# Routing chosen in two steps, the first batch's experts loaded first, late weights and adapter folds spread over batches 1 and 2

## The chip, the cores and the metric

One core of a Trainium2 chip runs the whole program. The metric is device time in microseconds (us) from start to end of one execution; lower is better. The core has five engines with their own instruction streams: TensorE (PE in the rows; PEld are its weight loads), VectorE (DVE), ScalarE (ACT), GpSimd (POOL) and SyncE (SP), which issues most DMA transfers. Each engine runs its stream strictly in program order and waits on semaphores.

## The reference, cut to what matters

A batch of 16 sequences x (256 tokens, width 256) goes through a mixture of experts, attention, an LSTM and an adapter layer:

```python
agg = concat([x.mean(1), head_proprio(x).mean(1), wrist_proprio(x).mean(1)], -1)
logits = (agg @ gate_w + gate_b) * (1 + scale(cond)) + shift(cond)   # 4 experts
w, i = top_k(softmax(logits), 2);  w = w / (w.sum(-1) + 1e-8)        # 2 experts per sequence
moe = sum_e w[e] * mask[e] * (gelu(x @ ew1[e] + eb1[e]) @ ew2[e] + eb2[e])
moe = moe + gelu(x @ sw1 + sb1) @ sw2 + sb2                          # the shared expert
x = x + attention(moe)              # 16 heads, rotary, softmax, projection
h = lstm(x, Wx, Wh), starting from cond                              # 256 steps
idx = argmin_b(loss(mean(h), mean(h*h), mu, sigma))                  # one sequence per adapter
out = x + h @ base_W + base_b + adapters(h; down, up, conv, idx)
```

An adapter's up and conv weights are multiplied once, ahead of use ("fold"): conv @ up, with the bias row conv @ up_b + conv_b + base_b.

## The kernel before

**Precision by splitting.** A float32 operand of TensorE is split into two float16 parts, hi and lo; a product takes three matmuls (hi hi, lo hi, hi lo). For weights, ScalarE writes hi (`cast`, line 971) and VectorE writes lo (`cut`, line 1159). Weights come in chunks of up to 1 MiB through four staging slots (`SLOTS`, line 154: two halves of the end of `hist`, two of `xw`); a chunk may be loaded when the chunk four places earlier is cut (`free`, line 470).

**Setup (lines 457 to 504, 916 to 920, 1116 to 1131, 1501 to 1522).** SyncE loads the shared expert, all of x in four sums chunks and all four experts. Each expert is split into `wsel` (two buffers, so experts 2 and 3 wait until 0 and 1 are stored) and stored as a float16 block of 2 MiB in the DRAM tensor `expert_blocks` (`scratch`). VectorE sums x over tokens, TensorE multiplies by the gate weights (`routing`, line 682), VectorE chooses two experts for each sequence (`choose`, `gate_table`) and TensorE spreads the table to all partitions. TensorE also does the shared expert's matmuls of batch 0. Then SyncE waits for all stores and the index (lines 491 to 494) and loads batch 0's two expert blocks back.

**The batch loop.** `phases` (line 390) emits one iteration per batch b; 0 to 2 are unrolled, the rest is a loop and an unrolled end. An iteration has 48 half-steps h: 16 for the shared expert (j = 0), 16 for each chosen expert (j = 1, 2); within 16, eight first-layer halves, then eight second-layer halves, six matmuls each. The tables `PE_AT`, `ACT_AT`, `DVE_AT` (lines 321 to 359) say which other work each engine puts at which half-step: attention of batch b-1 (from iteration 1), projection, LSTM and residual of batches b-2 and b-3 (from iterations 2 and 3). GE is the gelu of a hidden group on ScalarE, HL its lo part on VectorE, YE the result of an expert on ScalarE, AC its weighted sum on VectorE, CA the attention input, CX the split of the next x, EX the exponentials, MX the maxima. WH and WL are cast and cut of a late weight; FD and FO are a fold's matmuls on TensorE and its split on VectorE. Expert blocks are loaded by `expert_load` (line 496) when the buffer's last result (s_y) is out.

What sets the order: every engine's own program; for weights also SyncE's order and the four slots. In iteration 0 the eight folds stand at half-steps 18 to 32, and qkv and projection weights are split at its end; wx, wh, base and down weights are split in iteration 1 (half-steps 18 to 30). SyncE there issues (lines 545 to 567):

```python
expert_load(0, 0); expert_load(0, 1)
for i in range(QKV, QKV + 4): load_chunk(i)     # qkv, proj, wx, wh
x_load(1); adapter_load(0..7)                   # fold weights, 3 buffers
expert_load(1, 0); expert_load(1, 1); x_load(2)
load_chunk(base), load_chunk(down)
expert_load(2, 0)
```

## Time and profile before

| | us |
|---|---|
| median of 3 runs (1655.81 to 1662.82) | 1662.78 |
| the profiled execution | 1661.98 |
| its span, first to last instruction | 1660.2 |
| TensorE busy | 1297.1 (78%) |
| VectorE busy | 1034.1 (62%) |
| ScalarE busy | 918.6 (55%) |
| first expert matmul of batch 0 | 88.96 |
| start of iteration 1, 2, 3 | 140.36, 203.00, 276.15 |

Times of the trace are counted from the first instruction. A row of the order of time gives the start, the duration, the engine, the line, the operation with what it writes and reads, a count where several are merged, and in brackets how long the engine was idle before it and what released it. PEclk is TensorE's granted clock as a share of 2.4 GHz.

### The profile page before, as it was taken

To read this page: it belongs to the slowest core of one execution; us is meant where nothing else is said; L and a number is where in the kernel's file an instruction comes from. 1 tells how busy PE (TensorE), PEld (TensorE's weight loads), DVE (VectorE), ACT (ScalarE), POOL (GpSimd) and SP (SyncE) were. 2 spreads that over 40 slices of the span, in tenths; PEclk is the share of its full clock that TensorE was granted. 3 is DMA by queue.
4 is the path that set the end of the run, shared out by engine and by line. 5 is a ranking of instruction groups with operands and counts; after the bars stand their busy time and mean duration, and the time that the engine had idled before them with its cause. 6 is when DMAs were issued, how large, how long until landed. Compare 5 with 4: busy or idle time off the path is not lost.

```text
span 1660.2 us, 46252 instructions
## 1 busy us (share of the span) xinstructions
PE 1297.1 (78%) x17856; PEld 960.2 (58%) x17856; DVE 1034.1 (62%) x3142; ACT 918.6 (55%) x2132; POOL 11.4 (1%) x18
## 2 busy tenths in 40 slices
PE   3048898889798987888798879897889898765457
PEld 2036576767566665766576657675666666544334
DVE  7436556667576765767567657675767666654554
ACT  5216776666556665666566656665575666433211
POOL 2000000000000000000000000000000000000000
PEclk9579999999999999999999999999999999765655
DMA  8863222222222222121112122122212120010024
GB/s 281 295 234 134 103 64 73 58 77 61 73 65 72 66 71 67 59 78 59 28 57 79 55 73 66 72 66 73 66 59 78 66 65 15 14 52 15 8 78 131
DMA packets 114784, 132.93 MB, mean 80 GB/s; under 512 B 76646, under 2 KB 100841, under 8 KB 109163
## 3 DMA queue, kind: packets, MB, share of 16 engines
q1 hardware_dynamic: 114540, 129.68, 24.3%
q8 instruction: 153, 2.51, 0.6%
q14 instruction: 91, 0.75, 0.1%
HBM read 107.10 MB, written 22.57 MB: 78 GB/s over the span
## 4 chain that ended last, share of the span: by engine, by line
PE 43%; DVE 22%; issue 10%; ACT 10%; DVEq 1%; SPq 0%; ACTq 0%; DMA 0%
PE bank L662 7%; PE bank L676 6%; PE bank L859 5%; PE bank L871 5%; PE bank L876 4%; PE bank L804 3%; DVE mneg L1363 3%; DVE hh L1292 2%; PE bank L754 2%; PE bank L711 2%; DVE pre L1427 2%; DVE pre L1429 2%; ACT probs L1042 2%; DVE prod L1433 2%; ACT hh L992 2%
## 5 line engine op out<-in xcount | busy, mean ns | idle before, releaser
L662 PE MATMUL bank<-xs,wsel 128*128 128x256 f16 x1536 | 206.4, 275 | 45.3 <-issue 36.6
L1077 ACT ACTIVATE gates<-pre 128x128 f32<-128x128 f32 x256 | 80.3, 314 | 267.6 <-DVE pre L1429 266.1
L871 PE MATMUL bank<-hs,lstm_w 128*128 128x16 f16 x4096 | 143.7, 170 | 83.9 <-DVE hs L1440 51.6
L676 PE MATMUL bank<-hh,wsel 128*128 128x256 f16 x1536 | 203.2, 275 | 0.0
L871 PEld LDWEIGHTS bank<-hs,lstm_w 128*128 128x128 f16 x4096 | 132.8, 97 | 116.1 <-DVE hs L1440 68.2
L1427 DVE TENSOR_TENSOR pre<-bank,xw 128x128 f32<-128x128 f32 x256 | 74.1, 289 | 193.4 <-PE bank L876 190.4
L1363 DVE TENSOR_REDUCE mneg<-bank 128x2 f32<-128x512 f32 x256 | 168.6, 686 | 38.1 <-PE bank L769 38.1
L662 PEld LDWEIGHTS bank<-xs,wsel 128*128 128x128 f16 x1536 | 136.5, 98 | 82.3 <-issue 54.0
L1042 ACT ACTIVATE probs<-bank 128x512 f32<-128x512 f32 x256 | 140.4, 592 | 62.0 <-PE bank L804 52.9
L1292 DVE TENSOR_TENSOR hh<-sq,hh 128x512 f16<-128x512 f32 x192 | 131.9, 688 | 67.0 <-ACT hh L992 66.8
L676 PEld LDWEIGHTS bank<-hh,wsel 128*128 128x128 f16 x1536 | 137.6, 98 | 37.8 <-issue 22.4
L992 ACT ACTIVATE sq<-bank,wsel 128x256 f32<-128x256 f32 x256 | 121.4, 474 | 46.9 <-PE bank L662 46.7
L876 PE MATMUL bank<-hs,lstm_w 128*128 128x32 f16 x4096 | 142.6, 178 | 0.0
L662 PE MATMUL bank<-xs,wshared 128*128 128x256 f16 x768 | 107.9, 289 | 24.4 <-POOL xs L635 14.5
L1081 ACT ACTIVATE tanc<-gates 128x32 f32<-128x32 f32 x256 | 58.3, 228 | 118.0 <-DVE gates L1436 117.7
L876 PEld LDWEIGHTS bank<-hs,lstm_w 128*128 128x128 f16 x4096 | 121.6, 97 | 0.0
L992 ACT ACTIVATE hh<-bank,wsel 128x256 f16<-128x256 f32 x256 | 121.2, 473 | 0.0
L1440 DVE SCALAR_TENSOR_TENSOR hs<-gates,tanc 128x32 f16<-128x32 f32 x256 | 48.3, 189 | 97.4 <-ACT tanc L1081 97.4
L676 PE MATMUL bank<-hh,wshared 128*128 128x256 f16 x768 | 100.8, 276 | 4.8 <-DVE hh L1292 4.8
L859 PE MATMUL bank<-x,lstm_w 128*128 128x256 f16 x768 | 99.1, 282 | 3.7 <-DVE x L1402 3.7
L662 PEld LDWEIGHTS bank<-xs,wshared 128*128 128x128 f16 x768 | 72.0, 103 | 49.1 <-issue 24.3
L804 PE MATMUL bank<-probs,vp 128*32 128x256 f32 x1024 | 73.9, 409 | 25.6 <-ACT probs L1042 25.6
(199 smaller groups left out, 2042.8 us busy)
## 6 DMA issues: line engine op xcount, KB each, us to landing
wsel<-expert_blocks SPq DMA_DIRECT2D x32, 2053.0 KB, 8.0
expert_blocks<-wsel SPq DMA_DIRECT2D x8, 1024.0 KB, 9.8
xt<-in_xT SPq DMA_DIRECT2D x16, 256.0 KB, 2.7
xw<-in_ew SPq DMA_DIRECT2D x4, 1024.0 KB, 9.5
hist<-in_ew SPq DMA_DIRECT2D x4, 1024.0 KB, 8.4
xr<-in_xL SPq DMA_DIRECT2D x16, 256.0 KB, 2.8
mixed<-an SPq DMA_DIRECT2D x16, 256.0 KB, 2.1
an<-mixed SPq DMA_DIRECT2D x256, 16.0 KB, 1.9
```

The source lines that it names most:

```text
L662: ins = mm(bank[:, second * T:(second + 1) * T], w1[wp][:, c, ch * P:(ch + 1) * P], xs[:, xp, c, :], start=(second == 0 and k == 0 and c = ...
L676: ins = mm(y_bank[:, m * T:(m + 1) * T], w2[wp][:, ch, m * P:(m + 1) * P], hh[:, hp, ch, :], start=(ch == 0 and k == 0 and m == 0), stop=( ...
L804: ins = mm(bD[32 * j:32 * j + 32, (q % 2) * T:(q % 2 + 1) * T], vp[:, k, 4 * q + j, :], probs[:, (4 * q + j) % RING, k, :], start=(k == 0) ...
L859: ins = mm(bank[:, m * T:(m + 1) * T], wl[0][wp][:, cc, g * P:(g + 1) * P], x2[:, par, xp, cc, :], start=(m == 0 and n == 0 and cc == 0), ...
L871: mm(hb[:, g, 0:B], wl[1][1][:, cc, g * P:(g + 1) * P], last[:, 0, cc, prev, :], start=(g == 0 and cc == 0), stop=False, skip_group_check= ...
L876: ins = mm(hb[:, g, :].rearrange("p (n b) -> p n b", n=2), wl[1][0][:, cc, g * P:(g + 1) * P], last[:, :, cc, prev, :], start=False, stop= ...
L992: ins = A(dst, l1_bank[g % 2][:, m * T:(m + 1) * T], ACT.Gelu_apprx_tanh, bias=bias[:, 2 * g + m:2 * g + m + 1], scale=UN)
L1042: A(probs[:, h % RING, :, :], (bA, bB, bC)[h % 3][:].rearrange("p (k q) -> p k q", k=KC), ACT.Exp).then_inc(s_exp, 1)
L1077: A(gates[:, 0:GC], pre[:], ACT.Tanh, scale=UN / 2).then_inc(s_sig, 1)
L1292: V.tensor_tensor(lo, sq[:, g % 2, :].rearrange("p (m t) -> p m t", m=2), hi, ALU.subtract).then_inc(s_hs, 1)
L1363: V.tensor_reduce(mneg[:, :, h:h + 1], (bA, bB)[h % 2][:].rearrange("p (t k) -> p t k", t=TT), AX.X, ALU.max, negate=True).then_inc(s_mx, 1)
L1427: V.tensor_tensor(pre[:], hb[:, :, 0:B], xw[:, xp, :, s, :], ALU.add).then_inc(s_pa, 1)
```

## The change

- The routing runs twice (`ROUTES`): first on sums of batches 0 to 3 only (`EARLY_B`), then, at half-steps 23 to 44 of iteration 1, on all (steps SX, GI, RG, LO, RX, CH, GT, RT, GC).
- The first routing gives batch 0's two experts and, as the other two, the order of all four (`idx_first`). SyncE reads it and loads the experts in this order. The first two are split into `wsel` and used from there by batch 0; the others are split into the places of `lstm_w`, `probs`, `x2` and `hs`. Each part is stored to `expert_blocks` as it is cut; batch 1 is the first that loads blocks.
- The casts and cuts of the second chosen expert and of the other two stand in iteration 0 (half-steps 18 to 45), those of qkv, proj, wx, wh, base and down in iteration 1, as are the loads of the other three sums.
- Folds move to the end of iteration 1 (one) and iteration 2 (seven). Their weights come three adapters at a time through the slots, and the bias row is a third matmul (`fold_sel`, `fold_bias`) in place of four VectorE operations.
- Six small constants are issued by ScalarE; the setup's VectorE constants are cut in three (CN); GpSimd splits batch 0's x ahead of most of its fills.

```diff
@@ chunks
-        for src, (hi, lo) in zip((d["sw1"], d["sw2"]), block_parts(wshared)):
-            chunks.append((rows(src), hi, lo, None, WSCALE))
-        SUMS = range(len(chunks), len(chunks) + 4)
...
+        expert_parts = [block_parts(wsel[:, 0, :]), block_parts(wsel[:, 1, :]), block_parts(lstm_space),
+                        [(probs16[:, 0:W], probs16[:, W:2 * W]),
+                         (x2[:].rearrange("p m n c t -> p (m n c t)"), hs[:].rearrange("p m n c t b -> p (m n c t b)"))]]
+
+        chunks.append((sum_rows(0), None, None, None))
         for src, (hi, lo) in zip((d["sw1"], d["sw2"]), block_parts(wshared)):
...
+        for k in range(E):
+            for name, (hi, lo) in zip(("ew1", "ew2"), expert_parts[k]):
+                chunks.append((name, hi, lo, WSCALE))
@@ step tables
-        for e in range(EF):
-            PE_AT.setdefault(18 + 2 * e, []).append(("FD", e, 0))
-            DVE_AT.setdefault(19 + 2 * e, []).append(("FO", e, 0))
-        for n, (h, it) in enumerate(((43, 0), (45, 0), (18, 1), (22, 1), (28, 1), (30, 1))):
-            ACT_AT.setdefault(h, []).append(("WH", QKV + n, it))
-            DVE_AT.setdefault(h + 1, []).append(("WL", QKV + n, it))
+        for e, (h, it) in enumerate(((45, 1), (0, 2), (2, 2), (4, 2), (6, 2), (9, 2), (12, 2), (15, 2))):
+            PE_AT.setdefault(h, []).append(("FD", e, it))
+            DVE_AT.setdefault(h + 1, []).append(("FO", e, it))
+        for n, h, it in ((EXPERTS[2], 18, 0), (EXPERTS[3], 22, 0), (EXPERTS[4], 27, 0), (EXPERTS[5], 32, 0),
+                         (EXPERTS[6], 40, 0), (EXPERTS[7], 44, 0), (QKV, 0, 1), (PROJ, 8, 1), (LSTM_CHUNKS[0], 17, 1),
+                         (LSTM_CHUNKS[1], 20, 1), (BASE, 30, 1), (DOWN, 33, 1)):
+            ACT_AT.setdefault(h, []).append(("WH", n, it))
+            DVE_AT.setdefault(h + 1, []).append(("WL", n, it))
+        for n, h in ((SUMS[1], 23), (SUMS[2], 25), (SUMS[3], 27)):
+            DVE_AT.setdefault(h, []).append(("SX", n, 1))
+        for n, h, it in ((0, 35, 0), (1, 46, 0), (2, 13, 1)):
+            DVE_AT.setdefault(h, []).append(("CN", n, it))
+        DVE_AT[28].append(("GI", 1, 1))
+        PE_AT[29].append(("RG", 1, 1))
+        DVE_AT.setdefault(31, []).append(("LO", 1, 1))
+        ACT_AT[32].append(("RX", 1, 1))
+        DVE_AT.setdefault(40, []).append(("CH", 0, 1))
+        DVE_AT.setdefault(41, []).append(("CH", 1, 1))
+        DVE_AT.setdefault(42, []).append(("GT", 1, 1))
+        PE_AT[43].append(("RT", 1, 1))
+        DVE_AT[44].append(("GC", 1, 1))
@@ SyncE
+            x_load(0)
             load_chunk(0)
             load_chunk(1)
...
+            sp.wait_ge(s_first, 1)
+            first = [sp.value_load(idx_first[0:1, k:k + 1], min_val=0, max_val=E - 1) for k in range(2)]
+            p = EXPERTS[0]
+            load_chunk(p, first[0])
+            load_next(p + 1, first[0])
+            load_next(p + 2, first[1])
...
+            load_next(p + 3, first[1])
+            for dst, src in consts[4:]:
+                sp.dma_start(dst, src).then_inc(s_const, 16)
+            x_load(1)
+            sp.wait_ge(s_first, 2)
...
+            for n in range(2, 4):
+                for m in range(2):
+                    load_next(p + 2 * n + m, first[n])
+                    store_part(p + 2 * n + m - 4, first[n - 2])
+            load_next(QKV)
+            store_part(p + 4, first[2])
+            load_next(PROJ)
+            for i in range(p + 5, p + 8):
+                store_part(i, first[(i - p) // 2])
+
+            for k in range(E):
+                sp.wait_ge(s_blk[k], 64)
...
             expert_load(1, 0)
-
+            for i in LSTM_CHUNKS:
+                load_next(i)
             transfers(True, False, False, False, 1)
+            for i in SUMS[1:]:
+                load_next(i)
             x_load(2)
...
+            load_next(BASE)
+            expert_load(2, 0)
+            load_next(DOWN)
+            for i in range(FOLD0, NCH):
                 free(i - len(SLOTS))
...
+            x_load(3)
+            late_x_load(0)
+            mix(0)
+            expert_load(2, 1)
             sp.wait_ge(s_cd, 2 * EF)
...
+            sp.wait_ge(s_idx, 2)
+            expert_load(3, 0)
             sp.wait_ge(s_rd, 16)
-            transfers(True, True, True, False, 2)
@@ TensorE
                         if j >= 1 and g == 0:
+                            if isinstance(b, int) and b == 0:
+                                pe.wait_ge(s_lo, EXPERTS[2 * j - 2] + 1)
                             pe.wait_ge(s_wsel[j - 1], 16 * b + 16)
...
-                m = mm(h_bank[0:R + 1, 0:D], w[:, c, 0:R + 1], w[:, c, R + 1:], start=(c == 0),
-                           stop=(c == KC - 1))
-                m.then_inc(s_cp, 1)
+                    mm(h_bank[0:R + 1, 0:D], up[:, c, :], conv[:, c, :], start=(c == 0), stop=False,
+                       skip_group_check=True)
+                mm(h_bank[0:R + 1, 0:D], fold_sel[:, e, :], fold_bias, start=False, stop=True,
+                   skip_group_check=True).then_inc(s_cp, 1)
...
+            choice(0)
             pe.wait_ge(s_lo, 2)
             for h in range(2 * HC):
                 moe(h, 0)
-            routing()
+                if h == HC - 1:
+                    spread(0)
@@ ScalarE
+            for dst, src in early_consts:
+                act.dma_start(dst, src).then_inc(s_cond, 16)
+            act.wait_ge(s_cond, 16 * len(early_consts))
+            A(small[:, 256:288], small[:, 0:32], ACT.Exp, scale=-1.0).then_inc(s_ga, 1)
             cast(1)
...
+            choice_exp(0)
+            cast(2)
+            act.wait_ge(s_early, 16)
             for g in range(GROUPS):
+                if g == GROUPS - 1:
+                    cast(EXPERTS[0])
                 for i in range(4):
                     moe(("GE", 0, g, i), 0)
...
+            cast(EXPERTS[1])
             moe(("YE", 0), 0)
@@ VectorE
+            gate_inputs(0)
             cut(1)
...
+            logits(0)
+            choose(0, 0)
+            choose(1, 0)
+            first_two()
+            other_two()
+            cut(2)
+            gate_table(0)
+            for g in range(GROUPS):
+                if g == GROUPS - 1:
+                    cut(EXPERTS[0])
+                moe(("HL", 0, g), 0)
+                if g == 1:
+                    gate_copies(0)
             cut(EXPERTS[1])
```

## Rows read from the trace of the kernel before

**Rows 1.** Busy time by stage: stretch, length, busy us (x records), clock, DMA share, GB/s.

```profile
36.00:88.96 52.96, 0.80 (x3) 0.53 (x4) 23.80 (x51) 12.12 (x10) 0.00 (x0) 0.51 0.85 301
88.96:140.36 51.40, 33.55 (x225) 24.30 (x225) 24.72 (x54) 16.33 (x37) 0.00 (x0) 0.84 0.55 188
140.36:203.00 62.64, 52.64 (x479) 34.95 (x476) 35.73 (x64) 45.52 (x89) 0.00 (x0) 0.97 0.33 117
203.00:276.15 73.15, 66.21 (x826) 48.48 (x825) 42.83 (x118) 51.76 (x115) 0.00 (x0) 1.00 0.24 75
```

**Rows 2.** Order of time in the setup, ScalarE and VectorE (start, duration, then as described).

```profile
6.03 1.91 ACT L977 ACTIVATE wshared<-hist 128x2048 f16<-128x2048 f32 x1 [4.03 <-DMA hist<-in_sw]
13.24 4.71 DVE L1173 TENSOR_REDUCE small<-xw 128x8 f32<-128x680 f32 x6
16.45 0.23 ACT L1119 ACTIVATE small<-small 128x32 f32<-128x32 f32 x1 [5.52 <-DMA rev<-in_rev]
17.99 0.47 ACT L992 ACTIVATE sq<-bank,wshared 128x256 f32<-128x256 f32 x1
...
19.08 0.48 ACT L992 ACTIVATE hh<-bank,wshared 128x256 f16<-128x256 f32 x1
...
33.21 0.17 DVE L1202 TENSOR_SCALAR small<-small 128x32 f32<-128x32 f32 x1
...
34.92 0.20 DVE L1211 TENSOR_SCALAR small<-small 128x64 f32<-128x64 f32 x1
35.15 2.29 DVE L1163 SCALAR_TENSOR_TENSOR wsel<-xw,wsel 128x2048 f16<-128x2048 f32 x1
...
40.48 0.14 DVE L1233 RECIPROCAL route<-route 16x1 f32<-16x1 f32 x1
...
41.96 0.15 DVE L1241 SCALAR_TENSOR_TENSOR route<-route 16x4 f32<-16x4 f32 x1
...
47.60 0.14 DVE L1246 TENSOR_TENSOR route<-route 16x1 f32<-16x1 f32 x1
...
50.29 1.20 DVE L1260 TENSOR_SCALAR table<-ident,route 16x16 f32<-16x16 f32 x8
```

**Rows 3.** Order of time of SyncE's DMA issues.

```profile
80.64 1.95 SPq L502 DMA_DIRECT2D wsel<-expert_blocks  x2
...
186.43 0.35 SPq L502 DMA_DIRECT2D wsel<-expert_blocks  x1
```

**Rows 4.** DMA issues by line: count, KB each, median us from issue to landing.

```profile
wsel<-expert_blocks SPq DMA_DIRECT2D x32, 2053.0 KB, 8.0
expert_blocks<-wsel SPq DMA_DIRECT2D x8, 1024.0 KB, 9.8
...
xw<-in_ew SPq DMA_DIRECT2D x4, 1024.0 KB, 9.5
...
xw<-in_downT SPq DMA_DIRECT2D x1, 512.0 KB, 9.6
```

**Rows 5.** Order of time of TensorE: first chosen-expert matmuls of iteration 1.

```profile
160.33 1.48 PE L662 MATMUL bank<-xs,wsel 128*128 128x256 f16 x12
```

**Rows 6.** Order of time of VectorE and ScalarE in iteration 1.

```profile
142.94 0.69 DVE L1311 TENSOR_TENSOR cs<-acc,cs 128x512 f16<-128x512 f32 x1
...
184.82 0.86 ACT L1008 ACTIVATE yb<-bank,wsel 128x256 f32<-128x256 f32 x2
...
187.00 0.47 ACT L992 ACTIVATE sq<-bank,wsel 128x256 f32<-128x256 f32 x1
```

**Rows 7.** Order of time of TensorE: two folds in a row in iteration 0.

```profile
112.17 1.05 PE L703 MATMUL bank<-qT 128*65 128x256 f32 x4 [0.97 <-DVE hist L1282]
...
115.50 1.05 PE L703 MATMUL bank<-oT 128*65 128x256 f32 x4 [0.97 <-DVE hist L1282]
```

**Rows 8.** TensorE in stretches of 2 us: busy, granted clock, DMA share, GB/s.

```profile
28.00:30.00 2.00, 2.00 (x11) 0.50 0.00 0
...
124.00:126.00 2.00, 0.96 (x7) 1.00 0.46 131
```

More of the change, by code:

```diff
@@ L185, in mixer_kernel @@
-        chunks.append((rows(d["wh"]), wlo[0], wlo[1], None, WSCALE / 2))
-        chunks.append((rows(d["baseT"]), base_w[:, 0, :], base_w[:, 1, :], None, WSCALE / 2))
-        chunks.append((d["downT"], adapt[:, :, 0:KC * R], adapt[:, :, KC * R:2 * KC * R], None, WSCALE / 2))
+        chunks.append((rows(d["wx"]), whi[0], whi[1], WSCALE))
+        chunks.append((rows(d["wh"]), wlo[0], wlo[1], WSCALE / 2))
+        SUMS = [0] + [len(chunks) + n for n in range(3)]
+        for n in range(1, B // EARLY_B):
+            chunks.append((sum_rows(n), None, None, None))
@@ L188, in mixer_kernel @@
+        BASE = len(chunks)
+        chunks.append((rows(d["baseT"]), base_w[:, 0, :], base_w[:, 1, :], WSCALE / 2))
+        DOWN = len(chunks)
+        chunks.append((d["downT"], adapt[:, :, 0:KC * R], adapt[:, :, KC * R:2 * KC * R], WSCALE / 2))
+        NCUT = len(chunks)
+        FOLD0 = len(chunks)
+        for e in range(0, EF, 3):
+            chunks.append((None, None, None, None))
         NCH = len(chunks)
-        hi_count = [sum(n not in SUMS for n in range(i + 1)) for i in range(NCH)]
+        hi_count = [sum(n not in SUMS for n in range(i + 1)) for i in range(NCUT)]
@@ L212, in mixer_kernel @@
         s_lo = sem("s_lo")
-        s_blk = [sem("s_blk0"), sem("s_blk1")]
+        s_blk = [sem(f"s_blk{k}") for k in range(E)]
         s_bias = sem("s_bias")
@@ L473, in free, with load_next @@
                 sp.wait_ge(s_lo, i + 1)
[L475 to L482 removed]
+            def load_next(i, e=None):
@@ L1206, in gate_inputs @@
+            def gate_inputs(n):
+                if n == 0:
+                    link(V.memset(sums[:], 0.0))
+                    sum_x(SUMS[0])
+                    dve.wait_ge(s_ga, 1)
+                    link(V.tensor_scalar(small[:, 256:288], small[:, 256:288], 1.0, None, ALU.add))
+                    link(V.reciprocal(small[:, 256:288], small[:, 256:288]))
+                    link(V.tensor_tensor(small[:, 32:64], small[:, 0:32], small[:, 256:288], ALU.mult))
                 hp = T - LH
+                dve.wait_ge(s_lo, SUMS[-1 if n else 0] + 1)
```

371 lines of the change are left out of this document (187 added, 184 removed).

## The prediction

> **What bounds the kernel now.** I read the busy table by stage first. Call the run up to the first expert matmul the setup, and the unrolled iterations of the batch loop 0, 1 and 2. TensorE has 0.8 us of work in the 53 us from 36.0 to 88.96, 33.6 of 51.4 us in iteration 0, 52.6 of 62.6 in iteration 1 and 66.2 of 73.2 in iteration 2 [rows 1]. So the setup is bound by what stands ahead of TensorE, iteration 2 by TensorE itself, and iteration 1 lies between. The order of time then shows how the setup is spent: the routing index is complete at about 53 (its table ends at 51.5) [rows 2], yet SyncE issues the first expert load at 80.64 [rows 3], because it first waits until all four experts are loaded, split and stored. The DMA window of that stretch is 0.85 full [rows 1], so it is paced by 16 MiB of loads and stores. From iteration 3 on nothing differs, so I only ask when iteration 2 ends: 276.15 now [rows 1].
>
> **Setup after the change.** The first MiB, issued first of all, has landed when its cast starts at 6.03 [rows 2], some 5.3 us after its issue, and 2 MiB take 8.0 [rows 4], so I use 3 us per further MiB. The order is now x of batch 0 (0.25 MiB), x of batches 0 to 3, sw1, sw2: landed at about 6.6, 9.5 and 12.5 for the last three. The sums of four batches are half of the six reduces, 2.4 us [rows 2]: 9.0. Gate inputs, eight operations from 33.21 to 35.1 [rows 2], 1.9: 11; routing product about 0.9: 12. Meanwhile sw1 is cast (1.9) and cut (2.3) [rows 2]: 13.7, and only then, in VectorE's order, come the logits (five operations at the 0.2 us pitch of the choice, whose first eight run from 40.48 to 42.1 [rows 2]), the exponential 0.4, the choice 1.6 + 1.0 and the index 0.3: 18.0. SyncE reads a register and issues 0.8 after a release (the result of 184.82 + 0.86 is followed by the load at 186.43 [rows 3, 6]), so the loads of the chosen pair leave at 19.2 and land at 24.5, 27.5, 30.5 and 33.7.
>
> The unknown is the six small constants, now issued by ScalarE. In the trace the last of seven lands at 16.4 [rows 2], behind big loads. Lower end, an estimate: issued by 5, landed within the 4 us that remain until the sums end, no delay. Upper end: behind 3.25 MiB again, at about 14, which moves the start by 5 us. I take the lower end, because they no longer sit behind these loads in SyncE's order, and keep 5 us for the range. The Trainium skill, "DMA: Bandwidth & Descriptors", section on queues, rings and completion order, says that a DMA engine takes turns between the queues of the issuing engines; by it the constants cost 0 here, otherwise 5 us; no run so far has two queues, so the trace doesn't show it.
>
> VectorE goes on: other two (1.3), cut of sw2 (2.3), the gate table (47.60 to 51.5, 3.9 [rows 2]): 25.5, all ahead of the first hidden-layer difference. ScalarE's third gelu group waits for that: 26.2, ends 27.7 (four gelus take 1.45: 17.99 to 19.1 are the starts of first and fourth [rows 2]). Then come the cast of the first chosen w1 (29.6), its cut beside the last gelu group (31.9), the last difference (32.6) and TensorE's last two halves, 0.7 us each (12 matmuls in 1.48 [rows 5]): expert matmuls start at **34** instead of 88.96.
>
> **Iteration 0.** ScalarE has 32 gelus (11.7), six casts (11.5) and one result (0.85), 24 us; VectorE has six cuts (13.8), eight differences (5.2), constants (2.4), the sum and the x split (2.1), 23.5 us. They hand to each other in a fixed order. Written out it gives: cast of the second w1 to 38.0, its cut to 40.3; the third gelu group waits for VectorE until 41.0; cast, cut, gelus, ending with the first expert's last half at 49.5; casts to 52.2; the differences of the second expert wait behind a cut and the constants until 57.8; last casts to 65.3; x split at 66.8. That is 9 us of waits beside the 24. Landing doesn't bind: a slot's next load leaves when it is cut, and under load takes 9.5 us [rows 4], while each cast is 10 us or more behind that issue. TensorE's clock fell to 0.50 in the window after a pause (28 to 30) and was 1.00 where it worked about half the time (124 to 126) [rows 8]; I add 1 us. Iteration 1 starts at **68** instead of 140.36: **72.4 us gained**.
>
> **Iteration 1, given back.** Edits in order:
> - After the x split VectorE still has the last cut (2.3), constants (1.5), the sum (1.0), the qkv cut (1.75) and the attention input (1.15): this input ends 7.5 us after the start, instead of 3.3 (142.94 + 0.69 [rows 6] against 140.36 [rows 1]). TensorE's QK and the first difference wait: **+4.2**, and the proj cut in the rotary chain +0.7.
> - Expert 1's load waits for the last store. Last cut 70.3, store 5 to 9.8 [rows 4], load 8.0: 85 to 90. The matmuls that want it come 20 us after the start (160.33 [rows 5]), now 25: 93. Hidden, with 3 to 8 us of margin; if that goes, it is paid one for one.
> - Three x sums (7.2) and gate inputs (1.1) lie in VectorE's free time behind gelus (35.7 us busy of 62.6 [rows 1]); what is queued behind them are differences that TensorE needs 3 us later. The second routing product is about 1 us on TensorE: **+1.0**.
> - downT. SyncE's order is now baseT, expert load of batch 2, downT. That expert load waits for expert 1's result of batch 1, and ScalarE's next instruction but one behind this result is the cast of downT. So the cast waits for a 2 MiB load and downT's own landing: the result ends at 185.7 before; issue +0.8, downT +0.5, then about 9: the trace has 9.6 for downT behind an expert load [rows 4]. Cast 1.1, table load 1.3, so the next gelu comes 12.7 after the result instead of 1.3 (187.00 [rows 6]): **+11.4**; bounds 8 (half of the tail absorbed) and 13. Behind it stand ScalarE's gelus, VectorE's cut and its maxima, and TensorE for all of them.
> - The second choice: choice 2.6 and table 3.9 on VectorE before TensorE's spread (0.9), all in program order near the end of the iteration; behind the table VectorE has the x split, and TensorE its last scores and values. VectorE has pauses there, but TensorE's spread is due before them and waits 4 us: TensorE loses 5, and the first fold 1.7: **+6.7**, bounds 3 and 9.
>
> Sum +24.0: iteration 1 takes 86.6 and ends at 154.6 instead of 203.0.
>
> **Iteration 2.** Seven folds move in. One fold's four matmul records take 1.05 us, and its two halves and waits repeat every 3.3 us (112.17 to 115.50 [rows 7]), 1.9 more than the halves. A third product (bias rows) adds about 0.4. So 1.5 to 2.3 each, 10.5 to 16 in all; some pauses of this stage (7 us in all [rows 1]) take a part: I take **+11**, near the lower end since more work now lies between folds. Iteration 2 ends at 238.8 instead of 276.15.
>
> **Sum.** -72.4 + 24.0 + 11 = -37.4. On the profiled span of 1660.2: 1622.8; with the 1.8 us that this execution has outside its span (1661.98), 1624.6, so **1625**. The profiled execution lies 0.8 us under the median 1662.78, which I leave out.
>
> **Rivals.**
> - *Late and dear* (0.16): constants late (+5), folds at 16 (+5), margin on the store gone (+4), tail at 9 (+2): **1641**. For: all are upper ends of rows; against: they are independent.
> - *Cheap* (0.11): stall 8, tail 3, folds 7 by filling pauses: 1625 - 3.4 - 3.7 - 4 = **1614**. For: TensorE pauses 10 of 62.6 us in iteration 1 [rows 1]; against: every engine runs in program order, so few pauses lie where the new work does.
> - *Given back* (0.06): the queue order makes two more casts wait as downT does (wx behind batch 1's expert load, the late x sums behind another), 2 x 15: **1655**. Against: both should land 3 to 5 us early by the 3 us per MiB.
> - *Slower* (0.05): iterations 0 and 1 now consist of short matmul bursts between waits for cuts and casts, and TensorE stays at its 1.2 GHz level as in the window 28 to 30 [rows 8]. Then its work of 24 us (32 halves) + 52.6 [rows 1] doubles; of the pauses of both stages (9 + 34 by the sum above) perhaps 25 take some of it up: +52, **1677**. It decides from 45 us of added matmul time, that is, if the lower level holds for over half of both stages. Against: 1.00 was granted at about half busy [rows 8]. The Trainium skill, "TensorE: Matmul & The Clock Gate", on oscillation, says that bursts between waits can each start cold; it would make this rival true, and the trace agrees only after the longer pauses.
>
> **How the numbers follow.** Forecast 0.62. The range leaves out the two last rivals and some of both edges: 1609 to 1648 (the cheap case less 5; the dear one with 7 for waits that I didn't see). Within 0.5% of 1662.8 (8 us, about what a measurement can tell from no change) lies 'given back': 0.06; slower 0.05; faster 0.89.
>
> **What would show it.** First expert matmul at about 34 and iteration 1's shared matmuls at 68; ScalarE idle some 9 to 10 us before the cast of downT; VectorE's second gate table ahead of a TensorE pause of 4 to 5 us; iteration 2 at about 84 us with seven fold groups; iterations from 3 on unchanged to 1%. I am wrong if the setup still ends past 60, if ScalarE waits for chosen experts in iteration 0, or if the granted clock there is mostly 0.5.

## The result

| | before | after |
|---|---|---|
| median of these runs, us | 1659.3 (1651.9 to 1662.8) | **1617.2** (1616.5 to 1618.3) |
| profiled execution, its span, us | 1661.98, 1660.2 | 1617.32, 1615.5 |
| ratio of the medians | | **0.9736**, 95% interval 0.9704 to 0.9767 |

The change makes the kernel 2.6% faster. The prediction was 1625 with a range of 1609 to 1648: the sign and the range hold, the centre was 7.8 us too slow.

The first view of the changed kernel is busy time by stage (stretch, length, busy us and records of TensorE, its weight loads, VectorE, ScalarE and GpSimd, granted clock, DMA share, GB/s). The stages are cut at the same matmuls as in [rows 1]: the four lines are the end of the setup, then iterations 0, 1 and 2.

```profile
14.88:34.67 19.79, 15.65 (x99) 11.29 (x100) 15.61 (x58) 13.13 (x22) 0.00 (x0) 0.91 0.68 227
34.67:67.71 33.04, 23.62 (x194) 19.17 (x192) 22.16 (x26) 24.49 (x42) 0.00 (x0) 0.95 1.02 359
67.71:154.04 86.33, 60.21 (x502) 37.83 (x500) 58.33 (x136) 47.56 (x93) 0.00 (x0) 0.84 0.55 205
154.04:236.17 82.13, 77.94 (x869) 54.12 (x867) 48.54 (x132) 51.88 (x115) 0.00 (x0) 0.98 0.26 85
```

| the stage ends at, us | before [rows 1] | predicted | after |
|---|---|---|---|
| setup (first expert matmul) | 88.96 | 34 | 34.67 |
| iteration 0 | 140.36 | 68 | 67.71 |
| iteration 1 | 203.00 | 154.6 | 154.04 |
| iteration 2 | 276.15 | 238.8 | 236.17 |
| from there to the end of the span | 1384.1 | 1384 | 1379.3 |

The DMA share tells the story in one column: the loads and stores of the experts, which filled 0.85 of the DMA while TensorE stood still [rows 1], now fill all of it (1.02) beside 23.6 us of TensorE's work in iteration 0. What comes back is iteration 1 (86.3 us instead of 62.6) and iteration 2 (82.1 instead of 73.2).

The order of time shows the setup: ScalarE's exponential on the gate inputs, released by the last of the six constants; VectorE's index; SyncE's first load of a chosen expert; the first expert matmul. These answer to [rows 2, 3].

```profile
10.32 0.23 ACT L1208 ACTIVATE small<-small 128x32 f32<-128x32 f32 x1 [4.55 <-DMA ident<-in_ident]
...
18.86 0.16 DVE L1350 TENSOR_SCALAR idx_first<-route 1x2 int32<-1x2 f32 x1
...
20.59 0.41 SPq L494 DMA_DIRECT2D xw<-in_ew  x1
...
34.67 2.78 PE L727 MATMUL bank<-xs,wsel 128*128 128x256 f16 x24
```

The same view of iteration 1 has all its new waits (start, duration, what it is, idle time before it and who ended that). They answer to [rows 5, 6].

```profile
74.84 2.74 PE L789 MATMUL bank<-qkv_w,cs 128*128 128x512 f16 x6 [2.37 <-DVE cs L1426]
...
78.05 0.83 PE L727 MATMUL bank<-xs,wshared 128*128 128x256 f16 x6
...
113.08 0.46 PE L755 MATMUL bank<-gw,small 128*16 128x4 f32 x12 [1.20 <-DVE small L1316]
...
117.99 0.35 SPq L562 DMA_DIRECT2D wsel<-expert_blocks  x1
118.44 0.37 SPq L494 DMA_DIRECT2D xw<-in_downT  x1
...
127.41 1.06 ACT L1058 ACTIVATE hist<-xw 128x1024 f16<-128x1024 f32 x1 [9.92 <-DMA xw<-in_downT]
...
131.89 1.46 PE L727 MATMUL bank<-xs,wsel 128*128 128x256 f16 x6 [11.14 <-ACT hh L1073]
...
145.43 0.79 PE L767 MATMUL bank<-table,ones 16*128 16x128 f32 x2 [3.15 <-DVE table L1379]
146.16 2.74 PE L743 MATMUL bank<-hh,wsel 128*128 128x256 f16 x12
```

The reader is to see four things. QK starts 7.1 us into the iteration because VectorE's attention input `cs` is late. The second routing product costs a wait of 1.2. The cast of downT waits 9.92 us, for a transfer issued behind the expert load of line 562, and TensorE then waits 11.14 for the gelus behind that cast. The spread of the second gate table waits 3.15 for VectorE, and the twelve matmuls behind it run at half the pace (2.74 instead of 1.48).

In iteration 2 the folds look like this, against [rows 7]: one fold's matmuls (lines 780 and 782) and the half of the shared expert that follows them.

```profile
154.71 1.03 PE L780 MATMUL bank<-hist 128*65 128x256 f32 x4
155.66 0.64 PE L782 MATMUL bank<-hs_f 9*65 9x256 f32 x2
156.24 0.83 PE L727 MATMUL bank<-xs,wshared 128*128 128x256 f16 x6
```

One fold takes 1.53 us (154.71 to 156.24), and TensorE waits neither ahead of it nor behind it.

### The profile page after: what moved, and what is told of

It reads as the page before. It is cut to its first block, busy times and chain, and to the rows that moved or that the text cites. A ratio compares the mean times of both kernels' runs of the same rounds, so it can differ in the third digit from the quotient of the medians.

```text
span 1615.5 us, 46420 instructions
## 1 busy us (share of the span) xinstructions
PE 1314.2 (81%) x17890; PEld 965.6 (60%) x17890; DVE 1033.7 (64%) x3178; ACT 918.0 (57%) x2132; POOL 9.2 (1%) x18
## 4 chain that ended last, share of the span: by engine, by line
PE 47%; DVE 22%; issue 10%; ACT 10%; DVEq 1%; ACTq 0%; SPq 0%; DMA 0%
PE bank L727 8%; PE bank L743 7%; PE bank L939 5%; PE bank L951 5%; PE bank L956 4%; PE bank L884 4%; DVE mneg L1478 3%; PE bank L789 3%; DVE hh L1407 2%; PE bank L834 2%; DVE pre L1542 2%; DVE pre L1544 2%; ACT probs L1123 2%; DVE prod L1548 2%; PE bank L915 2%
## 5 line engine op out<-in xcount | busy, mean ns | idle before, releaser
L743 PE MATMUL bank<-hh,wsel 128*128 128x256 f16 x1536 | 216.2, 287 | 5.7 <-DVE hh L1407 5.7
L1478 DVE TENSOR_REDUCE mneg<-bank 128x2 f32<-128x512 f32 x256 | 168.6, 686 | 34.5 <-PE bank L849 34.3
L743 PEld LDWEIGHTS bank<-hh,wsel 128*128 128x128 f16 x1536 | 142.9, 102 | 49.3 <-issue 25.2
L727 PE MATMUL bank<-xs,wshared 128*128 128x256 f16 x768 | 108.2, 289 | 11.7 <-ACT hh L1073 10.1
```

The source lines that it names most:

```text
L727: ins = mm(bank[:, second * T:(second + 1) * T], w1[wp][:, c, ch * P:(ch + 1) * P], xs[:, xp, c, :], start=(second == 0 and k == 0 and c = ...
L743: ins = mm(y_bank[:, m * T:(m + 1) * T], w2[wp][:, ch, m * P:(m + 1) * P], hh[:, hp, ch, :], start=(ch == 0 and k == 0 and m == 0), stop=( ...
L1478: V.tensor_reduce(mneg[:, :, h:h + 1], (bA, bB)[h % 2][:].rearrange("p (t k) -> p t k", t=TT), AX.X, ALU.max, negate=True).then_inc(s_mx, 1)
```

## The experiments

Executions of one kernel differ here by several us: the changed kernel's 13 executions, over three runs, lie between 1612.5 and 1623.1 with a median of 1617.3, and the kernel before has 40 between 1651.9 and 1664.1 with a median of 1657.1. So an edit worth under 5 us is judged first by the length of its stage in the trace, and by the median only beside that. e1 to e3 ran beside e0_again, and e9 and e10 beside e8_after_5; e4 to e7 and e11 had only the kernel before beside them. This table has the starts of the stages in every trace; "rest" is the stretch from the start of iteration 3 to the end of the span, whose instructions no edit touches.

| kernel | first expert matmul | it. 1 | it. 2 | it. 3 | rest | span | median |
|---|---|---|---|---|---|---|---|
| changed kernel | 34.67 | 67.71 | 154.04 | 236.17 | 1379.3 | 1615.5 | 1617.2 |
| e0_again (the same) | 34.75 | 67.78 | 154.68 | 236.76 | 1382.2 | 1619.0 | 1616.5 |
| e8_after_5 (the same) | 35.68 | 70.38 | 156.25 | 237.84 | 1376.0 | 1613.8 | 1619.5 |
| e1_down_first | 34.77 | 67.84 | **143.66** | 225.76 | 1379.3 | 1605.1 | 1607.3 |
| e2_split_first | 34.88 | **81.50** | 164.15 | 246.24 | 1379.3 | 1625.5 | 1629.5 |
| e3_spread_late | 34.69 | 68.95 | **152.78** | 235.18 | 1371.7 | 1606.9 | 1617.3 |
| e9_spread_late_5 | 34.56 | 67.61 | **149.83** | 232.23 | 1371.8 | 1604.0 | 1614.9 |
| e4_fold_part | 35.00 | 68.05 | 155.54 | **232.44** | 1381.7 | 1614.1 | 1611.3 |
| e5_consts_sp | **38.74** | 71.79 | 159.30 | 242.16 | 1372.7 | 1614.9 | 1615.0 |
| e10_consts_sp_5 | **38.61** | 71.65 | 160.72 | 242.32 | 1365.2 | 1607.5 | 1609.7 |
| e6_table_late | **33.68** | 69.06 | 154.89 | 236.49 | 1375.6 | 1612.1 | 1613.9 |
| e7_all | 32.86 | 66.84 | **136.47** | 219.81 | 1379.7 | 1599.5 | 1602.4 |
| e11_all_sp | 36.54 | 71.91 | 143.42 | 225.49 | 1376.2 | 1601.7 | 1599.7 |

My theory was the prediction's own: the setup's gain comes from moving the load and split of six experts beside TensorE's work; of what is given back, the wait for downT is the largest piece; then come the second choice's spread and the folds. The rivals deny one piece each: that what waits there would only wait for something else.

### The changed kernel once more

> The changed kernel once more, unedited, as the base for small differences. Every theory: 1617 us, within 1.5 us; first expert matmul at 34.7, iterations 1, 2 and 3 starting at 67.7, 154.0 and 236.2.

Measured 1616.5 (1612.5 to 1620.8), with the stages as expected to 0.7 us. It is the standard for e1 to e3.

### downT ahead of the expert load

```
-            expert_load(2, 0)
             load_next(DOWN)
+            expert_load(2, 0)
```

> SyncE issues the load of downT ahead of batch 2's expert load instead of behind it. Queue theory (the cast of downT waits only for that order): ScalarE's 9.9 us in front of this cast are gone, iteration 2 starts at 144 instead of 154, total 1607. Rival 'hidden anyway' (the wait covers another one, say the second choice or the fold weights, which then shows): the pause moves to VectorE's second table or to the first fold and the total stays above 1612. Slower is excluded unless the expert load of batch 2, now 0.4 us later, is late for iteration 2, which has 20 us to spare.

Measured **1607.3** (1605.3 to 1611.0). The rows are SyncE's issue of downT, ScalarE's cast of it, the matmuls that waited 11.14 before, and the first matmuls of iteration 2; then the DMA issues of downT in both kernels (count, KB, median us from issue to landing), which answer to [rows 4].

```profile
106.15 0.34 SPq L494 DMA_DIRECT2D xw<-in_downT  x1
...
117.38 1.04 ACT L1058 ACTIVATE hist<-xw 128x1024 f16<-128x1024 f32 x1
...
121.85 1.15 PE L727 MATMUL bank<-xs,wsel 128*128 128x256 f16 x6 [1.12 <-ACT hh L1073]
...
143.66 0.83 PE L727 MATMUL bank<-xs,wshared 128*128 128x256 f16 x6
```

```profile
xw<-in_downT SPq DMA_DIRECT2D x1, 512.0 KB, 3.5
```

```profile
xw<-in_downT SPq DMA_DIRECT2D x1, 512.0 KB, 8.9
```

The cast follows ScalarE's routing exponential without a wait, TensorE's wait shrinks from 11.14 to 1.12, and iteration 1 takes 75.8 us instead of 86.3. These 10.5 us reach the end: the span is 10.4 shorter than the changed kernel's, and the median 9.2 less than that of e0_again beside it. Nothing else was late behind this wait: the spread of the second table waits as long as before (3.21 instead of 3.15). What the 512 KB cost is their place: alone they land in 3.5 us, behind the 2 MiB in 8.9, and the issue itself goes out 12 us earlier when it doesn't stand behind a load that waits for a buffer.

### All splits ahead of iteration 0

```
-        for n, h, it in ((EXPERTS[2], 18, 0), ... (EXPERTS[7], 44, 0), (QKV, 0, 1),
+        for n, h, it in ((QKV, 0, 1),
...
+            for i in EXPERTS[2:]:
+                cast(i)
             phases(act, emit)
...
-            cut(EXPERTS[1])
+            for i in EXPERTS[1:]:
+                cut(i)
```

> All eight expert chunks are cast and cut ahead of the batch loop again, in the order of the first choice; batch 0's experts are still used where they are split. So the early choice stays and only the spreading of the splits over iteration 0 is undone. Theory (about half of the 72 us came from the early choice and use in place, the rest from splits lying beside matmuls): the last cut ends at about 62, iteration 0 then takes 22 us, iteration 1 starts at 83 instead of 67.7, total 1632 (1629 to 1636). Rival 'transfers set the pace of iteration 0 in any order' (its transfer share is 1.02): iteration 1 starts where the last chunk has landed plus 10 us, within 3 us of 67.7, total under 1621.

Measured **1629.5** (1627.3 to 1631.7), 13.0 slower than e0_again. The rows are ScalarE's casts in iteration 0 and the matmuls behind them.

```profile
45.87 1.91 ACT L1057 ACTIVATE lstm_w<-hist 128x2048 f16<-128x2048 f32 x1 [4.01 <-DMA hist<-in_ew]
51.74 1.91 ACT L1057 ACTIVATE probs<-hist 128x2048 f16<-128x2048 f32 x1 [3.96 <-DMA hist<-in_ew]
57.46 1.91 ACT L1057 ACTIVATE x<-xw 128x2048 f16<-128x2048 f32 x1 [3.81 <-DMA xw<-in_ew]
...
60.88 4.38 PE L726 MATMUL bank<-xs,wsel 128*128 128x256 f16 x24 [23.22 <-ACT hh L1072]
...
81.50 2.78 PE L726 MATMUL bank<-xs,wshared 128*128 128x256 f16 x24
```

Put ahead of the gelus, three of the casts wait some 4 us each for a load, and TensorE waits 23.22 for the first gelus. In the changed kernel no cast of iteration 0 waits for a DMA: the loads land under the gelus between them. So the order (split between the phases, not ahead of them) is worth 13.8 us at the start of iteration 1, as the theory says, and the rival falls. Of that 3.7 come back in iteration 1, whose attention input is ready sooner here (its length is 82.7 instead of 86.3).

### The second choice's spread later

```
-        for e, (h, it) in enumerate(((45, 1), (0, 2), ...
+        for e, (h, it) in enumerate(((47, 1), (0, 2), ...
-            DVE_AT.setdefault(h + 1, []).append(("FO", e, it))
+            DVE_AT.setdefault(min(h + 1, 47), []).append(("FO", e, it))
-        PE_AT[43].append(("RT", 1, 1))
+        PE_AT[46].append(("RT", 1, 1))
```

> TensorE's spread of the second table moves from half-step 43 to 46 of iteration 1 and the first fold from 45 to 47. Theory (TensorE waits in program order for VectorE's table): its 3.2 us wait and the slow matmuls behind it shrink, iteration 2 starts at 150 to 151, total 1613.5. Rival 'VectorE or ScalarE is what is late there': total within 1 us of the unedited kernel.

Measured 1617.3 (1608.7 to 1618.0), though iteration 1 took 83.8 us in its trace instead of 86.3 and the span, of the quickest of its five executions, was 1606.9. By the median the rival had won, by the trace the theory. So it ran again, with more executions and the unedited kernel beside it:

> The late spread of the second choice once more, with more executions. Its first trace showed the matmuls' wait for the gate table gone (the stretch from the last projections to iteration 2 was 13.9 us instead of 18.2), yet the median stood at 1617.3. If stage gains carry to the end: 4.3 below the changed kernel of this call, 1612 to 1612.5. If the unchanged iterations give back what the early ones save (a clock that is granted by what went before): within 1.5 of the changed kernel.

> The changed kernel once more, with more executions, as the standard for the two runs beside it. 1616.5 by either theory, give or take 1.5.

Measured 1614.9 (1605.8 to 1621.3) against 1619.5 (1615.6 to 1623.1) for the unedited kernel: 4.6 lower, as the theory expects, but both above the totals expected (1612 to 1612.5, and 1616.5 give or take 1.5). TensorE at the spread, in the trace of e9_spread_late_5:

```profile
143.24 1.48 PE L743 MATMUL bank<-hh,wsel 128*128 128x256 f16 x12
...
146.74 0.48 PE L767 MATMUL bank<-table,ones 16*128 16x128 f32 x2
...
149.83 0.83 PE L727 MATMUL bank<-xs,wshared 128*128 128x256 f16 x6
```

The wait of 3.15 is gone, and the matmuls that ran for 2.74 behind it take 1.48. Iteration 1 takes 82.2 us instead of 86.3, 85.9 and 86.9 in the three traces of the unedited kernel: 3.7 to 4.7 gained. The first trace of the edit had gained less (83.8) because it reached the cast of downT 1.8 us later, behind matmuls at the lower clock; from that cast to iteration 2 the two traces of the edit take 22.3 and 22.5 us, the three without it 26.1 to 26.6. All 11 executions of this edit have a median of 1615.2, 2.1 below the 13 of the unedited kernel, and the two sets overlap. The wait and its removal are shown by the traces; that the whole of it reaches the end is not shown by the times.

### Folds without their product

```
-                for c in range(KC):
-                    mm(h_bank[0:R + 1, 0:D], up[:, c, :], conv[:, c, :], start=(c == 0), ...
+                if e == 0:
+                    (the same two matmul loops)
                 mm(h_bank[0:R + 1, 0:D], fold_sel[:, e, :], fold_bias, start=(e > 0), stop=True, ...
```

> The seven folds of iteration 2 leave out the product of up and conv weights and keep only the matmul of the bias rows, with the split and all waits; the adapters' folded weights are therefore without that product. It takes 7 x 0.97 us of matmuls from TensorE. Theory (TensorE is the bound of iteration 2, so each us of a fold is paid): iteration 2 is 6 to 7 us shorter (75.5 instead of 82.1), total 1610.5. Rival 'folds are half hidden in pauses': 2 to 4 us, total 1613 to 1615.

Measured 1611.3 (1597.6 to 1615.9). TensorE in iteration 2:

```profile
155.54 0.83 PE L727 MATMUL bank<-xs,wshared 128*128 128x256 f16 x6
156.30 0.64 PE L783 MATMUL bank<-hs_f 9*65 9x256 f32 x2
156.87 0.83 PE L727 MATMUL bank<-xs,wshared 128*128 128x256 f16 x6
```

Only the bias rows (0.57 from start to start) are left between the halves. Iteration 2 takes 76.9 us instead of 82.1. Seven products of 0.96 (1.53 less 0.57) lie in it, 6.7 us, and 5.2 of them come back: the folds are work on TensorE's path, of which pauses take up 1.5. That lies between the theory (6 to 7) and the rival (2 to 4): most of a fold is paid, not all of it. The times, which spread over 18 us, can't tell the two apart.

### The constants on SyncE's queue

```
             load_chunk(2)
+            for dst, src in early_consts:
+                sp.dma_start(dst, src).then_inc(s_cond, 16)
...
-            for dst, src in early_consts:
-                act.dma_start(dst, src).then_inc(s_cond, 16)
```

> The six small constants are issued by SyncE behind the three big loads, as before the change, instead of by ScalarE. Theory (on the same queue they land behind 3.25 MiB): the exponential on them starts at 13 to 14 instead of 10.3 and the first expert matmul comes 3 to 4 us later; total 1620.5. Rival 'the queue of the issuing engine makes no difference': exponential at 10 to 11, total 1617.

Measured 1615.0 (1605.4 to 1616.8). The rows are the last issue of a constant in the changed kernel; then, in this run, SyncE's first and last issue of one and ScalarE's exponential.

```profile
3.56 0.90 ACTq L1206 DMA_DIRECT2D ident<-in_ident  x1
```

```profile
3.36 3.23 SPq L522 DMA_DIRECT2D small<-in_condT  x1
...
8.60 0.42 SPq L522 DMA_DIRECT2D ident<-in_ident  x1
...
13.93 0.23 ACT L1208 ACTIVATE small<-small 128x32 f32<-128x32 f32 x1 [11.93 <-DMA ident<-in_ident]
```

The exponential moves from 10.32 to 13.93, as expected, and the first expert matmul from 34.67 to 38.74. So the two places of issue differ by 4.1 us at that point. The theory puts this on the queue, but the edit moves two things. The first constant, issued at 3.36, takes 9.0 us here, against 6.7 for the one that ScalarE issued at 3.56; and SyncE issues the last one 5.0 us later than ScalarE does (8.60), and that one lands after only 5.3. No run separates the queue from the later issue. Yet the median is no later. It ran again beside the unedited kernel:

> The six constants issued by SyncE behind the chunks, once more, with more executions. Its first trace had the exponential at 13.9 instead of 10.3 and the first expert's matmul at 38.7 instead of 34.7, yet the median stood at 1615.0. If stage losses carry to the end: 4 above the changed kernel of this call, 1620.5. If the later iterations take it back: within 1.5 of it.

Measured **1609.7** (1607.2 to 1610.9), 9.8 *below* the unedited kernel, with the first expert matmul at 38.61 and iteration 3 at 242.32, 4.5 to 6.2 later than in the three traces without the edit. Both expectations fail. The loss in the early stages is in both traces; a larger gain lies in the rest (1372.7 and 1365.2 us against 1376.0 to 1382.2), where no instruction differs. The two traces of the late spread have quick rests too (1371.7 and 1371.8), so that isn't peculiar to this edit. The last section comes back to it.

### Batch 0's table behind the expert's cuts

```
-            gate_table(0)
             for g in range(GROUPS):
                 if g == GROUPS - 1:
                     cut(EXPERTS[0])
                 moe(("HL", 0, g), 0)
-                if g == 1:
-                    gate_copies(0)
             cut(EXPERTS[1])
+            gate_table(0)
+            gate_copies(0)
```

TensorE's spread moves with it, behind the first projections of the first expert.

> VectorE makes the first gate table behind the cuts of the first chosen expert instead of ahead of the first hidden-layer difference, and TensorE spreads it in iteration 0. Theory A (VectorE's and ScalarE's chain of cuts and casts paces iteration 0, not the start of its matmuls): the first expert matmul comes 2 us earlier, but the table then stands in front of the next cut; iteration 1 starts within 0.7 us of 67.7, total 1616 to 1617.5. Theory B (the start sets the end): iteration 1 starts 2 us earlier, total 1615.

Measured 1613.9 (1609.4 to 1614.6). TensorE in iteration 0:

```profile
33.68 2.93 PE L727 MATMUL bank<-xs,wsel 128*128 128x256 f16 x24
...
47.13 4.46 PE L743 MATMUL bank<-hh,wsel 128*128 128x256 f16 x24 [2.78 <-DVE hh L1407]
```

The expert matmuls start 1.0 earlier, but iteration 1 starts at 69.06, later than either expectation, while the median lies below theory A's range. The second row says why iteration 1 is late: that group of 24 matmuls took 4.46 instead of 2.79, at the lower clock level, and the unedited kernel loses the same 1.7 us there in one of its traces (e8_after_5, last section). Less that, iteration 1 would start at 67.4: 0.3 of the 1.0 us come through, which is near theory A (the end of iteration 0 is set by VectorE and ScalarE handing splits to each other, not by its front). The next experiment has the same edit without such a loss: its expert matmuls start 1.8 earlier (32.86), and iteration 1 0.9 earlier (66.84). So a part of an earlier front comes through, less than theory B says; how large a part is not settled.

### All of it together

The edits of e1, e3 and e6, and the second group of small constants, which VectorE converted ahead of the attention input of iteration 1, moved behind it:

```
-        for n, h, it in ((0, 35, 0), (1, 46, 0), (2, 13, 1)):
+        for n, h, it in ((0, 35, 0), (1, 12, 1), (2, 13, 1)):
```

> downT ahead of the expert load, the spread and the first fold late, the first table late, and the second group of constants moved from the start of iteration 1 to half-step 12. If the terms add as in the single edits: -10, -3.5, 0 and -1.4: total 1602. If they overlap (the wait for downT had given VectorE time for the second choice): 1605 to 1608.

Measured **1602.4** (1599.4 to 1605.0), ratio 0.9671 (0.965 to 0.9692). QK and the half behind it, in iteration 1:

```profile
72.43 1.47 PE L789 MATMUL bank<-qkv_w,cs 128*128 128x512 f16 x6 [0.84 <-DVE cs L1426]
...
74.15 0.83 PE L727 MATMUL bank<-xs,wshared 128*128 128x256 f16 x6
```

Iteration 1 takes 69.6 us instead of 86.3. The 16.7 us are 10.5 (downT, e1), some 4.1 (spread, e9) and 3.0 here: the half behind QK starts 7.3 into the iteration instead of 10.3 (78.05 in the changed kernel), 1.5 because VectorE is free sooner and 1.3 because QK here runs at the upper clock (in e11_all_sp, below, it starts as soon and yet takes 2.49, so this 1.3 is not shown to come with the edit). The three sum to 17.6, so the waits are nearly independent. This version beats both kernels: it is 54.6 us (3.3%) under the kernel before that ran beside it, and its slowest execution is 7.5 under the quickest of the changed kernel's 13.

Adding the constants' edit to it:

> All the edits of the joint version (projection weight ahead of the expert weights, late spread, batch 0's table late, the conversion moved) and the six constants issued by SyncE as well. The joint version alone: median 1602.4, iteration 3 at 219.8 in its trace, 1379.7 from there to the end. The constants cost 4 to 6 up to iteration 3 in both of their traces, and both had a quicker rest (1372.7 and 1365.2). If a quicker rest comes with the constants' edit: iteration 3 at 224 to 226, rest 1365 to 1373, median 1592 to 1599. If it came by chance with the phase of the clock in those programs: iteration 3 at 224 to 226, rest 1376 to 1382, median 1602 to 1608.

Measured 1599.7 (1591.9 to 1603.5), ratio 0.9634 (0.9607 to 0.966), with iteration 3 at 225.49 and a rest of 1376.2 in its trace. The trace goes with the theory of chance (rest 1376 to 1382), the median lies between the two (1592 to 1599, 1602 to 1608). Against the joint version without it the interval overlaps: no difference is shown.

## Why the prediction was right, step by step

**The setup: right, for its reasons.** Routing by four batches, constants ahead of the gate, index, two experts: first expert matmul at 34.67 instead of 34. The index is complete at 19.0, where I had 18.0, and two terms make that up, about half each: the constants landed at 10.3, 0.9 us after the sums ended (VectorE's wait for the exponential), where I had 0; and sw1 landed at 10.1 (issued at 1.65, 8.4 us later), where I had 9.5. The upper bound of 5 us was that of one queue: e5 has 3.6 at the exponential and 4.1 at the first expert matmul, for the queue and the later issue together. SyncE's first load left 1.6 us after the index (18.86 + 0.16 to 20.59), not 1.2, which cost nothing: no cast of a chosen expert waits for its load. The prediction cited the Trainium skill, "DMA: Bandwidth & Descriptors", section "Queues, rings and completion order", on DMA engines that take turns between the queues of the issuing engines. The trace agrees: the last constant left ScalarE at 3.56 and landed at 10.3, while a MiB that SyncE had issued before it, at 2.71, took 10.7 us and landed at 13.4.

**Iteration 0: right.** Predicted 33 us and 1 for the clock; measured 33.04, the clock's part hidden in this trace (e8_after_5, the same kernel, pays 1.7 for it). That loads land in time was argued from 9.5 us a load and 10 us between casts; in the trace no cast waits for a DMA (`xw<-in_ew` took 9.6), and e2 shows what the spread order is worth, 13.8 us.

**Iteration 1: the sum right (86.3 for 86.6), the terms less so.**
- QK late, +4.2: its input was ready 7.1 us after the start, where I had 7.5, and 3.3 before: +3.8. The cause holds (e7 takes 1.5 of it away by moving 1.5 us of VectorE's work). Not in the sum: QK then ran at the lower clock, 1.3 more.
- The second routing product, +1.0: a wait of 1.20 and 0.46 of work, 1.7.
- Expert 1's load hidden: right. It was issued at 75.03 and the first chosen expert's matmul at 93.18 did not wait.
- downT, +11.4: 10.5 by e1, by the mechanism named, with the 9 us that I took for it (8.9).
- The second choice, +6.7 with the first fold's 1.7: TensorE waits 3.15, where I had 4, and loses 1.3 behind that at the lower clock, 4.4 together where I had 5; e9's edit takes 4.1 away. The first fold stays and costs 1.5. So 5.9, by the order named.

With 0.7 for the cut of the projection, which no run tested, these come to 23.9; the stage grew by 23.7. Two terms were 0.7 and 0.9 too small and two 0.9 and 0.8 too large: that the sum came out to 0.3 is luck.

**Iteration 2, +11: measured +9.0.** The size of a fold is the mis-sized term: 1.53 us, at the lower end of 1.5 to 2.3. In [rows 7] two folds stand 3.3 us apart with waits of 0.97 for VectorE, and I took a part of these waits over; in iteration 2 the rows have none. Three of VectorE's five operations of a fold went with the bias matmul (not four, as the list of changes has it). Seven folds are 10.7, and the stage's pauses take 1.7.

**The rest: put at nothing, and most of the miss.** Of 7.8 us, 2.6 lie in the stages (238.8 against 236.17) and 4.7 in the rest, 1379.3 against 1384.1. The instructions are the same, as I wrote, but not their time: TensorE stands still where the loop begins again for 31.8 us in the kernel before and for 18.2 here (last section), and is busy 8.4 us more. Besides, the sum was made against one execution of 1661.98, and the kernel before has a median of 1657.1 over 40. Stages alone say 40.0 us gained (276.15 less 236.17), and the medians of 40 and of 13 executions 39.8. So against the medians the sum of -37.4 misses by 2.4.

**The rivals.** *Given back* didn't come: no other cast of iteration 1 waits as downT's does. *Slower* neither: the granted clock was 0.95 and 0.84 in iterations 0 and 1; in iteration 1 it had been 0.97 [rows 1], and 2.6 us of that stage's growth (QK and the twelve matmuls behind the spread) are at the lower level. Of *late and dear* the constants came to 0.9 us. *Cheap* was right to let pauses take a part of the folds, but its stall of 8 (10.5), its tail of 3 (5.9) and its folds of 7 (9.0) were too small. Its 1614 is nearer to 1617.2 than my 1625, by the rest alone: up to iteration 3 it says 227.7, my sum 238.8, and 236.17 was measured.

## What to carry to other kernels

A small transfer that an in-order engine needs soon doesn't belong behind a large one on the same queue, above all not behind one that waits for a buffer: here its place cost 10.5 us for 512 KB, and the swap of two issue lines gave them back. Work spread between phases should be checked for the engine that waits for its *last* step (the gate table ahead of TensorE's spread), since every in-order engine waits there too; a few positions later cost nothing. And a sum against one profiled execution carries that execution's luck: measure how far the unchanged stages of one kernel differ from run to run, before a few us are put down to an edit, and look whether code that is the same also waits the same.

## What the runs showed of the hardware that was not expected

**The same instructions meet the lower clock in different places.** Iteration 0 of the changed kernel and of e8_after_5, which is the same kernel: groups of 12, 24 or 36 matmuls of 256 columns in the order of time (the last row of the second is cut off by the window), and behind each kernel's a stretch of 2 us of the busy table (the granted clock stands behind the last "(x0)"), the changed kernel's first.

```profile
39.60 4.46 PE L727 MATMUL bank<-xs,wsel 128*128 128x256 f16 x24 [2.15 <-ACT hh L1073]
...
47.45 2.79 PE L743 MATMUL bank<-hh,wsel 128*128 128x256 f16 x24 [0.77 <-DVE hh L1407]
...
66.39 1.49 PE L743 MATMUL bank<-hh,wsel 128*128 128x256 f16 x12 [2.93 <-DVE hh L1407]
```

```profile
42.00:44.00 2.00, 2.00 (x11) 1.45 (x10) 0.35 (x1) 2.00 (x3) 0.00 (x0) 0.52 1.04 308
```

```profile
40.61 2.94 PE L727 MATMUL bank<-xs,wsel 128*128 128x256 f16 x24 [2.15 <-ACT hh L1073]
...
48.46 4.46 PE L743 MATMUL bank<-hh,wsel 128*128 128x256 f16 x24 [2.29 <-DVE hh L1407]
52.75 2.79 PE L727 MATMUL bank<-xs,wsel 128*128 128x256 f16 x24
...
62.04 5.76 PE L743 MATMUL bank<-hh,wsel 128*128 128x256 f16 x36 [2.00 <-DVE hh L1407]
69.06 1.16 PE L743 MATMUL bank<-hh,wsel 128*128 128x256 f16 x9 [1.26 <-DVE hh L1407]
```

```profile
50.00:52.00 2.00, 2.00 (x12) 1.41 (x10) 1.78 (x1) 0.00 (x0) 0.00 (x0) 0.50 0.98 363
```

A group of 24 takes 2.8 to 2.9 us at the upper level (2.4 GHz) and 4.46 where most of it falls to the lower (granted clock 0.50 to 0.52, 1.2 GHz). In the changed kernel the slow group is the one at 39.60, after a pause of TensorE; the group at 47.45 waits 0.77 for VectorE, where it waits 2.29 in e8_after_5, so the loss is covered. In e8_after_5 the slow group is that at 48.46, also after a pause; the next follows without a wait, and iteration 0 takes 34.7 us instead of 33.0. The slow 36 matmuls at 62.04 are covered again: the next wait is 1.26 instead of 2.93. In e0, e1, e4, e5, e9 and e10 no uncovered stretch of that kind occurs in iteration 0 (33.0 to 33.1 us by the table of stages); e3 has one (34.3). The same group after the same pause of 2.15 us ran at the lower level in one execution (39.60) and at the upper in the other (40.61). The Trainium skill, "TensorE: Matmul & The Clock Gate", in its section on oscillation, says that bursts between waits can each start cold; the trace agrees for some bursts and not for others. So a short stretch at the lower level costs up to 1.7 us or nothing, by what stands behind it, and it moves between executions of one kernel.

**The unchanged rest varies with the clock.** The stretch from iteration 3 to the end, in the changed kernel and in e10_consts_sp_5:

```profile
236.17:1615.50 1379.33, 1136.21 (x16224) 842.69 (x16220) 882.50 (x2814) 777.58 (x1859) 0.00 (x0) 0.92 0.20 61
```

```profile
242.32:1607.50 1365.18, 1122.30 (x16224) 836.75 (x16220) 882.33 (x2814) 775.99 (x1859) 0.00 (x0) 0.93 0.20 62
```

The same 16224 matmul records are busy 13.9 us less (1136.21, 1122.30), and the stretch is 14.2 us shorter; VectorE and ScalarE are busy alike. So here the difference is TensorE's pace, with no single place: the four parts of the stretch that I compared (up to iterations 6, 8 and 14, and from there) are all shorter, by 1.9, 3.4, 4.9 and 4.0.

**The same loop waits differently in the two kernels.** In the kernel before the rest was 1384.1 us with TensorE busy for 1127.8, so it stood still for 256.2 us, against 243.1 in the changed kernel and 241.8 to 244.4 in the 13 traces of the table above. The difference lies in one row of TensorE's waits from iteration 3 to the end, that of the LSTM's matmuls (us in total, times, longest), the kernel before first:

```profile
PE bank L871 <- issue: 31.8, 10, 3.6
```

```profile
PE bank L951 <- issue: 18.2, 5, 3.8
```

"issue" means that no releaser shows. The pauses stand at the end of batches 4, 6, 8, 10 and 12, where the loop, whose body is two batches, begins again. Its code is the same in both kernels, yet there are two pauses at each of these places in the kernel before and one in every one of the 13 traces (17.2 to 18.7 us in all). In each of the 75 pauses of the 14 traces a 16 KB transfer of the kind "instruction" starts 2.4 to 3.2 us before the pause ends. That TensorE waits there for its own program, and that the change moved where the loop lies in it, is a reading that fits and that no run tests. Nor do the times show what it is worth: TensorE is busy 8.4 us more in the changed kernel's trace, and the medians differ by no more than the stages do.

**Open: why the constants' edit is faster.** Its nine executions lie between 1605.4 and 1616.8, with a median of 1610.4, against 1617.3 for the 13 of the unedited kernel, though its setup is 4 us longer; the granted clock of the whole span is 0.918 to 0.930 against 0.912 to 0.918. That a later start changes where the clock falls in the rest is one reading, and the joint version with and without the edit doesn't bear it out clearly (1599.7 and 1602.4, overlapping). I settle on none.
